# A message product moved ahead of its transpose in a one-core graph network kernel

## What was changed

The product is now made before the transpose. VectorE makes the affine form of z (`scale_z`, four groups ahead), takes its maximum with 0 and adds the logarithm in one instruction (`soften`), and multiplies by the gate (`message`); all three read and write SBUF. ScalarE no longer makes relu. TensorE transposes only the product, four transposes for each group where there were twelve matmuls. ScalarE, in place of VectorE, copies the turned rows from PSUM to the ring and sets the index column (`take_rows`), one group after each of its four stages and for the batch before.

```diff
--- before.py
+++ after.py
@@ -45,7 +45,7 @@
     RZ = 8
     DITER = NG // RZ
     MR = 10
-    LAG = 10
+    LAG, AHEAD = 10, 4
     PER = 2 * MR
     MID = 15
     MIDS = FIRST // PER
@@ -273,7 +273,7 @@
         shot, a = carve(q_space, a, SD, GE)
         MSUM, a = carve(arena, 0, NT, F)
         soft, a = carve(arena, a, RZ, GE)
-        gate_rows, a = carve(arena, a, 2, GE)
+        msg_t, a = carve(arena, a, 2, GE)
         outs, _ = carve(q_space, 0, NI, NB * F)
         h_space = H[:].rearrange("p a b -> p (a b)")
         gate, a = carve(h_space, 0, RZ, GE)
@@ -386,9 +386,9 @@
         norm.var, norm.root = sem("norm_var"), sem("norm_root")
         norm.ready = sem("norm_ready")
         ms = Sems()
-        ms.z_in, ms.act_step, ms.relu_ready = ring("msg_z_in", RZ), sem("msg_act_step"), sem("msg_relu_ready")
-        ms.abs_ready, ms.ln_ready = sem("msg_abs_ready"), sem("msg_ln_ready")
-        ms.gate_taken, ms.turned = sem("msg_gate_taken"), sem("msg_turned")
+        ms.z_in, ms.act_step, ms.dve_step = ring("msg_z_in", RZ), sem("msg_act_step"), sem("msg_dve_step")
+        ms.abs_ready, ms.ln_ready, ms.soft_ready = sem("msg_abs_ready"), sem("msg_ln_ready"), sem("msg_soft_ready")
+        ms.msg_t_ready, ms.turned = sem("msg_t_ready"), sem("msg_turned")
         ms.row_ready, ms.scattered, ms.pads_zeroed = (
             sem("msg_row_ready"), ring("msg_scattered", RZ), sem("msg_pads_zeroed"))
         sg = Sems()
@@ -727,7 +727,7 @@
                 at = back8(d, s, 0)
                 if at:
                     g = group_of(*at)
-                    sp.wait_ge(ms.relu_ready, g + 1)
+                    sp.wait_ge(ms.dve_step, g + 1)
                     sp.wait_ge(ms.abs_ready, g + 1)
                     sp.dma_start(zin[:, s, :], square(z_tab, g)).then_inc(ms.z_in[s], 16)
                 if isinstance(d, int) and d == 0:
@@ -1009,16 +1009,12 @@
 
             def gates(d, s):
                 act.wait_ge(ms.z_in[s], eight_of(d) * 16 + 16)
-                act.wait_ge(ms.turned, group_of(d, s) + 1)
+                act.wait_ge(ms.msg_t_ready, group_of(d, s) + 1)
                 nc.scalar.activation(gate[:, s, :], zin[:, s, 0:GE], ACT.Sigmoid, bias=bn[:, 10:11], scale=bn[:, 8:9])
 
             def size(d, s):
                 nc.scalar.activation(soft[:, s, :], zin[:, s, GE:2 * GE], ACT.Abs, bias=bn[:, 11:12], scale=bn[:, 9:10]
                                      ).then_inc(ms.abs_ready, 1)
-
-            def positive(d, s):
-                nc.scalar.activation(core[s], zin[:, s, GE:2 * GE], ACT.Relu, bias=bn[:, 11:12], scale=bn[:, 9:10]
-                                     ).then_inc(ms.relu_ready, 1)
 
             def small_power(d, s):
                 g = group_of(d, s)
@@ -1029,6 +1025,15 @@
                 g = group_of(d, s)
                 act.wait_ge(ms.act_step, g + 1)
                 nc.scalar.activation(soft[:, s, :], soft[:, s, :], ACT.Ln, bias=1.0).then_inc(ms.ln_ready, 1)
+
+            def take_rows(d, s):
+                g, q = group_of(d, s), s % 2
+                act.wait_ge(ms.turned, g + 3)
+                if not (isinstance(d, int) and d == 0):
+                    act.wait_ge(ms.scattered[s], eight_of(d) * (16 * GT))
+                nc.scalar.copy(mrow[:, s, :, 0:F], PS[:, 2 + q, :].rearrange("p (a b) -> p a b", b=F))
+                nc.scalar.copy(mrow[:, s, :, F:F + 1].rearrange("p a b -> p (a b)"), columns(src_f, g)
+                               ).then_inc(ms.row_ready, 1)
 
             def four(d, s, stage):
                 for n in range(SL):
@@ -1037,14 +1042,25 @@
                         stage(*at)
 
             def pass2(d, s):
+                def rows(n):
+                    at = back8(d, s + n, SL)
+                    if at:
+                        take_rows(*at)
                 if s % SL == 0:
-                    for stage in (gates, size, positive, small_power, logarithm):
-                        four(d, s, stage)
+                    four(d, s, gates)
+                    rows(0)
+                    four(d, s, size)
+                    rows(1)
+                    four(d, s, small_power)
+                    rows(2)
+                    four(d, s, logarithm)
+                    rows(3)
 
             act.wait_ge(norm.ready, 1)
-            act.sem_inc(ms.relu_ready, RZ)
+            act.wait_ge(ms.pads_zeroed, 1)
+            act.sem_inc(ms.row_ready, 2)
             act.sem_inc(ms.abs_ready, RZ)
-            in_eights(act, 0, pass2)
+            in_eights(act, SL, pass2)
 
 
         @block.vector
@@ -1425,30 +1441,44 @@
                 if not (isinstance(j, int) and j < SD - 1):
                     add_sum(k * PER + (base + o - SD + 1), (o + 1) % SD)
 
+            def scale_z(d, s):
+                g = group_of(d, s)
+                dve.wait_ge(ms.z_in[s], eight_of(d) * 16 + 16)
+                v.tensor_scalar(core[s], zin[:, s, GE:2 * GE], bn[:, 9:10], bn[:, 11:12],
+                                ALU.mult, ALU.add).then_inc(ms.dve_step, 1)
+
+            def soften(d, s):
+                g = group_of(d, s)
+                dve.wait_ge(ms.ln_ready, g + 1)
+                dve.wait_ge(ms.dve_step, g + (RZ + 1))
+                v.scalar_tensor_tensor(soft[:, s, :], core[s], 0.0, soft[:, s, :], ALU.max, ALU.add
+                                       ).then_inc(ms.soft_ready, 1)
+
             def message(d, s):
 
                 g, q = group_of(d, s), s % 2
-                dve.wait_ge(ms.turned, g + (RZ + 1))
-                if not (isinstance(d, int) and d == 0):
-                    dve.wait_ge(ms.scattered[s], eight_of(d) * (16 * GT))
-                v.tensor_copy(gate_rows[:, q, :], PS[:, 2 + q, :]).then_inc(ms.gate_taken, 1)
-                dve.wait_ge(ms.gate_taken, g + 1)
-                v.tensor_tensor(mrow[:, s, :, 0:F], PS[:, q, :].rearrange("p (a b) -> p a b", b=F),
-                                gate_rows[:, q, :].rearrange("p (a b) -> p a b", b=F), ALU.mult)
-                v.tensor_copy(mrow[:, s, :, F:F + 1].rearrange("p a b -> p (a b)"), columns(src_f, g)
-                              ).then_inc(ms.row_ready, 1)
+                dve.wait_ge(ms.soft_ready, g + 1)
+                dve.wait_ge(ms.turned, g + 1)
+                v.tensor_tensor(msg_t[:, q, :], gate[:, s, :], soft[:, s, :], ALU.mult).then_inc(ms.msg_t_ready, 1)
 
             def pass2(d, s):
+                if isinstance(d, int) and (d, s) == (0, 0):
+                    for n in range(AHEAD):
+                        scale_z(0, n)
+                for n, stage in ((1, soften), (2, message)):
+                    at = back8(d, s, n)
+                    if at:
+                        stage(*at)
                 if back8(d, s, 0):
                     for k, o in sorted_of(d, s):
                         sum_sorted(k, o)
-                at = back8(d, s, 2)
+                at = back8(d, s, -AHEAD)
                 if at:
-                    message(*at)
+                    scale_z(*at)
 
             dve.wait_ge(norm.ready, 1)
-            dve.wait_ge(ms.pads_zeroed, 1)
-            dve.sem_inc(ms.row_ready, 2)
+            dve.sem_inc(ms.msg_t_ready, RZ)
+            dve.sem_inc(ms.dve_step, RZ)
             dve.wait_ge(sg.sums_zeroed, 1)
             dve.sem_inc(sg.sum_added, SD)
             in_eights(dve, 2, pass2)
@@ -1726,31 +1756,24 @@
                              start=t == 0, stop=t == GT - 1)
                 ins.then_inc(sg.sum_ready, 1)
 
-            def turn_parts(d, s):
+            def turn_msg(d, s):
                 g, q = group_of(d, s), s % 2
-                pe.wait_ge(ms.relu_ready, g + (RZ + 1))
+                pe.wait_ge(ms.msg_t_ready, g + (RZ + 1))
                 pe.wait_ge(ms.row_ready, g + 1)
                 for t in range(GT):
-                    turn(PS[:, 2 + q, t * P:(t + 1) * P], gate[:, s, t * P:(t + 1) * P], ident[:])
-                for t in range(GT):
-                    mm(PS[:, q, t * P:(t + 1) * P], core[s][:, t * P:(t + 1) * P], ident[:], is_transpose=True,
-                       start=t == 0, stop=False, skip_group_check=True)
-                pe.wait_ge(ms.ln_ready, g + 1)
-                for t in range(GT):
-                    ins = mm(PS[:, q, t * P:(t + 1) * P], soft[:, s, t * P:(t + 1) * P], ident[:],
-                             start=False, stop=True, skip_group_check=True)
+                    ins = turn(PS[:, 2 + q, t * P:(t + 1) * P], msg_t[:, q, t * P:(t + 1) * P], ident[:])
                 ins.then_inc(ms.turned, 1)
 
             def pass2(d, s):
                 at = back8(d, s, 2)
                 if at:
-                    turn_parts(*at)
+                    turn_msg(*at)
                 if back8(d, s, 0):
                     for k, o in sorted_of(d, s):
                         sum_sorted(k, o)
 
             pe.wait_ge(norm.ready, 1)
-            pe.sem_inc(ms.turned, RZ)
+            pe.sem_inc(ms.turned, 2)
             in_eights(pe, 2, pass2)
```

## What the kernel has to compute

```python
z = jnp.concatenate([node_feats[src], node_feats[dst], edge_feats], axis=1)
z = z @ W.T + b
mean = jnp.mean(z, axis=0)
var = jnp.mean(jnp.square(z - mean), axis=0)
z = (z - mean) * jax.lax.rsqrt(var + BN_EPS) * gamma + beta
msg = jax.nn.sigmoid(z[:, :H]) * jax.nn.softplus(z[:, H:])
agg = jnp.zeros_like(node_feats).at[src].add(msg)
return node_feats + agg
```

## Baseline

| what | value |
|---|---|
| time, median of 3 runs | 3732.42 us (3729.25 to 3738.36) |
| the profiled execution's own time, and its span | 3740.88 us, 3739.0 us |
| busy in the span: PE, DVE, ACT, POOL | 2841.3, 1822.0, 1441.1, 2511.2 us |
| chain that ended last, by engine | POOL 36%, PE 33%, issue 15%, DVE 7% |
| its largest line | POOL m_tab L824, 19% |
| all 784 scatters (L824) | 782.8 us busy, 999 ns each, 275.3 us idle before them, 234.0 of it "issue" |
| 512-column ACT eviction from PSUM (L997) | 684 ns |
| ACT sigmoid from SBUF (L1013) | 807 ns |
| 512-column DVE scalar_tensor_tensor (L1135) | 751 ns |
| 512-column DVE tensor_scalar, int16 in (L1366) | 381 ns |

### One profiled run, no edit

How to read it: one execution, slowest core, us unless ns; L and a number is a source line. 1 busy time by engine, 2 the same in 40 slices (tenths; PEclk the granted TensorE clock), 3 DMA queues, 4 the chain that set the end, 5 groups by cost and what they waited for, 6 DMA issues and landing times.

```text
span 3739.0 us, 69277 instructions
## 1 busy us (share of the span) xinstructions
PE 2841.3 (76%) x17402; PEld 2049.0 (55%) x17403; DVE 1822.0 (49%) x4062; ACT 1441.1 (39%) x2435; POOL 2511.2 (67%) x2545
## 2 busy tenths in 40 slices
PE   1788888868888885898888899994554445888648
PEld 1466666645555554654444444453554445878648
DVE  7555555555555556533333333333322224666348
ACT  3333333230000000522222222226998887877600
POOL 4577777567777771477777777774777777777730
PEclk9788998969989998999999999996677877998879
DMA  4133333235444542598888888886766565888358
GB/s 117 67 102 102 103 102 101 86 119 180 165 165 161 169 164 94 177 323 287 286 285 292 287 284 289 285 281 248 255 223 223 196 216 205 289 267 270 114 179 265
DMA packets 339100, 750.07 MB, mean 201 GB/s; under 512 B 66425, under 2 KB 130269, under 8 KB 333857
## 3 DMA queue, kind: packets, MB, share of 16 engines
q1 hardware_dynamic: 242656, 497.83, 38.9%
q0 software_dynamic: 93440, 218.82, 19.2%
q10 hardware_dynamic: 2880, 32.11, 2.2%
HBM read 465.29 MB, written 283.22 MB: 200 GB/s over the span
## 4 chain that ended last, share of the span: by engine, by line
POOL 36%; PE 33%; issue 15%; DVE 7%; DMA 4%; DVEq 3%; ACT 1%; SPq 0%; POOLq 0%; ACTq 0%
POOL m_tab L824 19%; PE PS L1532 9%; POOL arena L792 9%; POOL H L792 8%; PE PS L1542 8%; PE PS L1725 3%; PE PS L1605 2%; PE PS L1528 2%; DMA m_tab<-Q,pos_i 1%; PE PS L1709 1%; DMA Q<-base_tab 1%; PE PS L1704 1%; PE PS L1587 1%; DVEq L1133 1%; DVEq L413 1%
## 5 line engine op out<-in xcount | busy, mean ns | idle before, releaser
L792 POOL DMA_INDIRECT Q<-h_tab,src_i x960 | 958.5, 998 | 405.9 <-issue 273.6
L824 POOL DMA_INDIRECT m_tab<-Q,pos_i x784 | 782.8, 999 | 275.3 <-issue 234.0
L792 POOL DMA_INDIRECT H<-p_tab,src_i x400 | 384.1, 960 | 234.2 <-issue 119.8
L1542 PE MATMUL PS<-Q 128*128 x2684 | 423.7, 303 | 145.4 <-DVE arena L1125 62.9
L997 ACT ACTIVATE arena<-PS,LB 128x512 f32<-128x512 f32 x392 | 248.3, 684 | 719.4 <-PE PS L1709 719.4
L1542 PEld LDWEIGHTS PS<-Q 128*128 128x128 f32 x2684 | 357.8, 206 | 231.5 <-issue 227.6
L792 POOL DMA_INDIRECT arena<-p_tab,src_i x384 | 366.5, 954 | 117.1 <-issue 116.2
L1434 DVE COPY arena<-PS 128x512 f32<-128x512 f32 x196 | 135.4, 691 | 571.4 <-DMA m_tab<-Q,pos_i 442.6
L1709 PE MATMUL PS<-arena,WC 128*128 128x512 f32 x784 | 369.9, 594 | 0.0
L1704 PE MATMUL PS<-H,Q 128*128 x1464 | 359.2, 388 | 0.0
L1734 PE MATMUL PS<-ident,H 128*128 128x128 f32 x784 | 146.9, 319 | 275.4 <-DVE Q L1438 239.4
(11 more groups left out here) (238 smaller groups left out, 4717.7 us busy)
## 6 DMA issues: line engine op xcount, KB each, us to landing
z_tab<-arena SPq DMA_DIRECT2D x196, 512.0 KB
Q<-z_tab SPq DMA_DIRECT2D x196, 512.0 KB, 5.8
Q<-m_tab SPq DMA_DIRECT2D x234, 264.0 KB, 3.6
arena<-in_edge_t SPq DMA_DIRECT2D x196, 256.0 KB, 3.3
m_tab<-arena SPq DMA_DIRECT2D x48, 792.0 KB
m_tab<-src_i SPq DMA_DIRECT2D x112, 264.0 KB
arena<-dst_tab SPq DMA_DIRECT2D x196, 128.0 KB, 4.2
count_tab<-Q SPq DMA_DIRECT2D x11, 1568.0 KB
```

Of the source, the lines that this page charges most:

```text
L792: nc.gpsimd.indirect_dma_start(row(s, k), None, table, bass.IndirectOffsetOnAxis(src_i[:, t:t + 1], 0)).then_inc(landed[s], 16)
L824: nc.gpsimd.indirect_dma_start(m_tab, bass.IndirectOffsetOnAxis(pos_i[:, t:t + 1], 0), mrow[:, s, k, :], None).then_inc(ms.scattered[s], 16)
L1542: ins = mm(pair_sums(m % k.banks, slice(0, F)), row(t), oh[:, t * P:(t + 1) * P], start=t == 0, stop=t == n_tiles - 1, skip_group_check=True)
```

## Timing with the edit

Change in run time: +1.7%.

The kernel after takes 3792.07 us (median of 8 runs, 3784.05 to 3800.88) against 3730.48 us (median of 8) for the kernel before, timed with it. The ratio is 1.0167, with a 95% interval of 1.0152 to 1.0183, so the change costs about 62 us. The profiled executions have spans of 3794.2 and 3739.0 us, 55.2 us apart.

The account below looks back on a forecast made before the run. The prediction took GpSimd's scatters to bound pass 2. It added 73 us of scatter stretch and 4 us of later first rows, 3732 + 77 = 3809 us, but named 3805 us, in a range of 3765 to 3865.

Parts of the forecast that it names:

- The first step: Pass 2: GpSimd's scatters bound it at 5.06 us a group; ScalarE and TensorE gains or losses below that do not count.
- The price of the three instructions: Pass 2: multiply 0.15, max-and-add 0.17, affine form perhaps 0.05 us of scatter stretch; 0.37 us a group, 73 us in all.
- The 0.15 us taken from the one-hots: Pass 2 with sums: scatter stretch per one-hot, 18.4 us over 120, used to price the new instructions.
- The delay of the first rows: Start of pass 2: the first rows come later by about a batch's sigmoids, 4 us.
- ScalarE, put under GpSimd at 4.7 us a group: Pass 2: ScalarE swaps a relu for two copies, near 4.7 us a group, under GpSimd's new 5.4.
- The rival: Pass 2: the sums' DMA traffic stretches scatters, not VectorE; about 3722 us. No own chance; faster 0.05, within 0.3% 0.07.
- Which instructions hold up a scatter: Pass 2: VectorE work with both inputs in SBUF stretches scatters, 1.29 us against 0.97 beside a PSUM-reading instruction.

## Review

### Why the prediction was right, and where it was off

The prediction was 3805 us in a range of 3765 to 3865, slower at 0.88. Measured were 3792.07 us, 1.0167 times the kernel before.

**The cause.** VectorE's three new instructions of each group read and write SBUF only, two of them with two SBUF inputs, and they hold up GpSimd's scatters, which bound this stage (pass 2). The 784 scatters were busy for 842.2 us instead of 782.8; the 59.4 us more are the loss. With the same change, but the max, the addition and the multiply passing their value through a PSUM bank, so that none has two SBUF inputs, the kernel took 3737.9 us, 1.0007 times the kernel before (0.9991 to 1.0023), although VectorE then worked 144 us more. One added multiply with two SBUF inputs in each group made the kernel before 1.0079 times as long; the same with one input in PSUM, 0.9995 times.

**The first step, that GpSimd bounds the stage and what TensorE and ScalarE win is worth nothing: right.** TensorE's busy time fell by 264.8 us, and the time from the first to the last scatter still grew from 1020.8 to 1080.0 us. In the whole stage GpSimd waited for rows from ScalarE for 3.7 us, as the waits of the kernel after say:

```profile
POOL m_tab L824 <- issue: 235.2, 771, 0.3
...
POOL m_tab L824 <- ACT Q L1035: 3.7, 12, 0.3
```

**The price of the three instructions, put at 0.37 us a group and 73 us in all: right in kind, a quarter too high.** It was 0.30 us a group (59.4 over 196). The 0.15 us taken from the one-hots for a multiply held where a multiply stood alone: the one added to the kernel before cost 29.9 us of scatter time over 196. By instruction: the multiply was put at 0.15 us and cost 0.17 (34.2 us over 196), the max-and-add at 0.17 and cost 0.09 (17.1 us), the affine form at 0.05 and cost 0.02 (4.8 us); the one-hots took 3.3 us more in all. The mis-sized term is the max-and-add; that the multiply erred the other way helped the sum by luck. Its price was scaled up from the one-hot by an estimate of 0.75 us for its duration, but it took 0.69 us. More than that, an average price for an instruction holds only where it meets the scatters at random. Here VectorE works in bursts with the order max-and-add, multiply, affine form, 1.66 us a turn. A scatter that the multiply has held up ends 0.84 us after it, the next starts 0.30 us later, and that one meets the next multiply again. So of the scatters before the first one-hot the multiply stretched 83 and the max-and-add 27. With the multiply taking one input from PSUM, where the max-and-add now put it, the scatters under the max-and-add lost 36.2 us instead of 17.1, and the kernel still took 3776.7 us: taking away one of two neighbours gave back about 15 us (17.7 us of scatter time) where its own scatters had lost 34.

**The delay of the first rows, put at 4 us: wrong.** From the square root before this stage (L1007, at 2543.15 and 2539.50 us) to the first scatter it was 32.7 us before and 32.5 us after. The copy of the first rows does stand behind the next four sigmoids, but the four relus (2.92 us) that stood ahead of the logarithms are gone, and so is VectorE's pair of instructions in front of the row. The prediction counted only the first of these. Its terms add up to 3809 us, and it named 3805 without saying why.

**ScalarE, put under GpSimd at 4.7 us a group: right that it stays there.** It was busy for 420.5 us of the 528 between 2572 and 3100 us, in which GpSimd made 387 scatters: 4.3 us a group, under GpSimd's 5.5. Its copy from PSUM took 0.576 us rather than the 0.68 assumed. ScalarE was idle for 248.4 us before these copies, 190.1 of it waiting for earlier scatters to free their rows.

**The rival, that DMA traffic and not VectorE stretches the scatters: it fell.** In the kernel after, where no sums run beside the scatters, the DMA share is lower than before (0.59 and 0.62 between 2960 and 3060 us) and the scatters are longer (1.048 and 0.963 us). The kernels with one added multiply both have a share of 0.62 there, and between 2700 and 3100 us a scatter took 1011 ns with both inputs in SBUF and 968 with one in PSUM.

**Which instructions hold up a scatter: right, on a row that could not show half of it.** The prediction set two scatters side by side, one of 0.97 us beside a multiply that reads PSUM and one of 1.29 us beside a one-hot with two SBUF inputs. That multiply began at 3479.68 us, 0.35 us into its scatter, and so late a start stretched no scatter even with two SBUF inputs, as the 97 multiplies below show. What ran when that scatter started at 3479.33 us was the copy out of PSUM:

```profile
3478.96 0.69 DVE L1434 COPY arena<-PS 128x512 f32<-128x512 f32 x1 [2.29 <-PE PS L1740]
```

The conclusion holds over the whole stage: of the 114 scatters under the multiply 110 were stretched, and none of the 196 under PSUM-reading work of the kernel before. By the Trainium skill, "SBUF — State Buffer", section "SBUF: two separate sides", a VectorE instruction with two SBUF inputs and a GpSimd instruction that reads SBUF exclude each other, each for its whole length, and one in a two-port performance mode clashes with GpSimd too. On the instructions with two SBUF inputs the traces agree; the affine form held up scatters too (27 of 37), and no run shows in which mode it ran. On the length the Trainium skill and the trace differ: 97 of the multiplies added to the kernel before started 0.15 to 0.9 us into a scatter, and all took their usual 0.68 us and the scatters theirs, 0.96 to 0.98. The measurement decides: to an instruction with two SBUF inputs, only a moment near a scatter's start was open.

### What to carry to other kernels

Where GpSimd's indirect DMAs set the pace, count VectorE's instructions by where their inputs lie, not by their time. Moving a product ahead of a transpose moved its inputs from PSUM to SBUF and cost 59 us on another engine, although it saved 1,568 matmuls; a PSUM bank as the place between VectorE's instructions gave it back. When several such instructions follow each other, price them together, since a scatter that one of them lets go may be caught by the next.

### What the runs showed of the hardware

- To VectorE's instructions with two SBUF inputs a scatter of this kernel is sensitive only near its start. Held there, it ends about 0.84 us after the VectorE instruction; one that starts 0.15 us or more after the scatter neither stretched it nor was stretched (97 of 97 in the kernel before with the added SBUF multiply). The scatters under the multiply took 1.27 us on average (0.972 + 34.2 / 114).
- An instruction with a single SBUF input holds up a scatter too, when it is the affine form from SBUF to SBUF, which takes 0.54 us (27 of 37 scatters stretched in the kernel after). It was itself held up later in a scatter: with everything through PSUM, 51 of the 196 affine forms started 0.47 to 0.59 us into a scatter, took 0.61 to 0.73 us and ended 1.19 to 1.20 us after its start, and the scatter took its 0.97 (2705.47 and 2705.96 us below). The max from SBUF into PSUM took 0.69 us for the same 512 columns and stretched next to nothing: 1 of 104.

```profile
2705.47 0.97 POOL L824 DMA_INDIRECT m_tab<-Q,pos_i  x1 [0.30 <-issue]
...
2705.96 0.71 DVE L1447 TENSOR_SCALAR dst_f<-Q,bn 128x512 f32<-128x512 f32 x1
```

- TensorE's granted clock was 0.50 (the 1.2 GHz level) through the part of the stage without sums, where it was busy for some 20 us in 100, and the transposes took 434 ns between 2700 and 3100 us. This cost nothing: the kernel with everything through PSUM had the same clock and the time of the kernel before.
